# Four T matrices gathered without waits, and three sets of split operands

## What was changed

- The table is laid out with the partition as its outermost axis, so one row of T for one partition (8 KB) is at `p * 100 + token - 1`, and one index per entry serves every gather; a chunk is picked by an offset into the row. One iota is left of four.
- T[0] is gathered in 4 chunks, T[1] in 2, T[2] and T[3] in one piece each, one after the other with no waits between them. Chunk 0 of T[0] is gathered twice: first into the fp32r buffer, with the cast made by the transfer, then as float32.
- The loads of x wait for the issue of gathers (`gather_begun`) in place of their landing.
- There are three sets of split buffers; entry 2 is multiplied chunk by chunk too. Casts and subtractions go by single chunks.
- The sum is written over x in place and stored from there. There are 21 warm-up matmuls in place of 24.

```diff
-CUTS = 2
-WARM_MATMULS = 24
+SLOTS = 3
+BANKS = 2
+WARM_MATMULS = 21
 HALVES = 2
 HALF = N // HALVES
 LAST = BC - 1
-STREAMED = CUTS
-PAIRS = 2
-PAIR = TILES // PAIRS
-assert BC == 4 and STREAMED == 2
+assert BC == 4 and TILES == 4
+PIECES = {0: (1, 1, 1, 1), 1: (2, 2), 2: (4,), 3: (4,)}
...
-    table = nc.dram_tensor("table", [K * P * TILES, D], F32, kind="ExternalInput").ap()
+    table = nc.dram_tensor("table", [P * K, TILES * D], F32, kind="ExternalInput").ap()
     out = nc.dram_tensor("out", [BC, P, TILES, N], F32, kind="ExternalOutput").ap()
-    table_by_half = table.rearrange("r (h n) -> (r h) n", h=HALVES)
-    table_by_pair = table.rearrange("(r c) n -> r (c n)", c=PAIR)
-    table_by_partition = table.rearrange("(r c) n -> r (c n)", c=TILES)
...
         @block.sync
         def _(sp):
             sp.dma_start(token[:], tokens).then_inc(token_loaded, 16)
-            sp.wait_ge(zeros_ready, 1)
-            for c in range(PAIR):
-                sp.dma_start(x_in[0][:, c], x[0, :, c]).then_inc(x_chunk_loaded[c], 16)
-            sp.wait_ge(t_half_loaded[0], 16)
-            sp.dma_start(x_in[0][:, PAIR:], x[0, :, PAIR:]).then_inc(x_pair_loaded[0][1], 16)
-            for h in range(PAIRS):
-                sp.wait_ge(t_chunk_loaded[PAIR + h], 16)
-                pair = slice(h * PAIR, (h + 1) * PAIR)
-                sp.dma_start(x_in[1][:, pair], x[1, :, pair]).then_inc(x_pair_loaded[1][h], 16)
-            sp.wait_ge(t_pair_loaded[1], 16)
-            sp.dma_start(x_in[2][:], x[2]).then_inc(x_loaded[2], 16)
-            sp.wait_ge(t_loaded[2], 16)
-            sp.dma_start(x_in[3][:], x[3]).then_inc(x_loaded[3], 16)
...
             for b in range(LAST):
+                sp.dma_start(out[b], x_in[b][:])._wait_ge(y_ready, (b + 1) * TILES).then_inc(y_stored, 16)
             for m in range(TILES - 1):
-                sp.wait_ge(y_ready, (LAST * TILES + m + 1) * HALVES)
-                sp.dma_start(out[LAST, :, m], y_out[LAST][:, m]).then_inc(y_stored, 16)
-                stores += 1
-            sp.wait_ge(y_ready, BC * TILES * HALVES - 1)
-            sp.dma_start(out[LAST, :, TILES - 1, :HALF], y_out[LAST][:, TILES - 1, :HALF]).then_inc(y_stored, 16)
-            stores += 2
-            sp.wait_ge(y_stored, stores * 16)
+                sp.dma_start(out[LAST, :, m], x_in[LAST][:, m])._wait_ge(
+                    y_ready, LAST * TILES + m + 1).then_inc(y_stored, 16)
+            sp.dma_start(out[LAST, :, TILES - 1, :HALF], x_in[LAST][:, TILES - 1, :HALF])._wait_ge(
+                y_ready, BC * TILES).then_inc(y_stored, 16)
+            sp.wait_ge(y_stored, (LAST + TILES + 1) * 16)
...
         @block.gpsimd
         def _(pool):
-            nc.gpsimd.iota(half_row[:], [[1, HALVES]], base=0, channel_multiplier=TILES * HALVES).then_inc(rows_ready, 1)
-            nc.gpsimd.iota(chunk_row[:], [[1, TILES]], base=0, channel_multiplier=TILES).then_inc(rows_ready, 1)
-            nc.gpsimd.iota(pair_row[:], [[1, PAIRS]], base=0, channel_multiplier=PAIRS).then_inc(rows_ready, 1)
-            nc.gpsimd.iota(partition_row[:], [[0, BC]], base=0, channel_multiplier=1).then_inc(rows_ready, 1)
-            pool.wait_ge(half_index_ready, 1)
-            for h in range(HALVES):
-                pool.indirect_dma_start(
-                    t_in[0][:, 0, h * HALF:(h + 1) * HALF], None, table_by_half,
-                    bass.IndirectOffsetOnAxis(ap=half_index[:, h:h + 1], axis=0)).then_inc(t_half_loaded[h], 16)
-            pool.wait_ge(chunk_index_ready, 1)
-            for c in range(1, TILES):
-                pool.indirect_dma_start(
-                    t_in[0][:, c], None, table,
-                    bass.IndirectOffsetOnAxis(ap=chunk_index[:, c:c + 1], axis=0)).then_inc(t_chunk_loaded[c], 16)
-            pool.wait_ge(pair_index_ready, 1)
-            for h in range(PAIRS):
-                pool.indirect_dma_start(
-                    t_in[1][:, h * PAIR:(h + 1) * PAIR].rearrange("p c n -> p (c n)"), None, table_by_pair,
-                    bass.IndirectOffsetOnAxis(ap=pair_index[:, h:h + 1], axis=0)).then_inc(t_pair_loaded[h], 16)
-            pool.wait_ge(partition_index_ready, 1)
-            pool.wait_ge(x_pair_loaded[1][1], 16)
+            nc.gpsimd.iota(row_number[:], [[0, 1]], base=-1, channel_multiplier=K).then_inc(row_number_ready, 1)
             pool.indirect_dma_start(
-                t_in[2][:].rearrange("p c n -> p (c n)"), None, table_by_partition,
-                bass.IndirectOffsetOnAxis(ap=partition_index[:, 2:3], axis=0)).then_inc(t_loaded[2], 16)
-            pool.wait_ge(x_loaded[2], 16)
-            pool.indirect_dma_start(
-                t_in[3][:].rearrange("p c n -> p (c n)"), None, table_by_partition,
-                bass.IndirectOffsetOnAxis(ap=partition_index[:, 3:4], axis=0)).then_inc(t_loaded[3], 16)
+                t_high[0][:, 0], None, table, bass.IndirectOffsetOnAxis(ap=index[:, 0:1], axis=0),
+                element_offset=0, engine_sem=gather_begun)._wait_ge(index_ready, 1).then_inc(t_high_loaded, 16)
+            for b in range(BC):
+                c = 0
+                for i, chunks in enumerate(PIECES[b]):
+                    gather = pool.indirect_dma_start(
+                        t_in[b][:, c:c + chunks].rearrange("p c n -> p (c n)"), None, table,
+                        bass.IndirectOffsetOnAxis(ap=index[:, b:b + 1], axis=0),
+                        element_offset=c * D, engine_sem=gather_begun)
+                    gather.then_inc(t_loaded[b][i], 16)
+                    c += chunks
...
+            for w in range(WARM_MATMULS):
+                warm = nc.tensor.matmul(y_sum[1][:, 0].rearrange("p (r n) -> p r n", r=N // P), zeros[:],
+                                        zeros[:].unsqueeze(1).broadcast_to([P, N // P, P]), start=True, stop=True)
+                if w == 0:
+                    warm._wait_ge(zeros_ready, 1)
+            def tile(b, m):
+                return y_sum[b % BANKS][:, m]
...
+            pe.wait_ge(x_low_ready, 1)
+            pe.wait_ge(t_high_loaded, 16)
+            for m in range(TILES):
+                nc.tensor.matmul(tile(0, m), t_high[0][:, 0, columns(m)], x_high[0][:, 0], start=True, stop=False)
+                nc.tensor.matmul(tile(0, m), t_high[0][:, 0, columns(m)], x_low[0][:, 0], start=False, stop=False)
+            pe.wait_ge(t_low_ready, 1)
+            for m in range(TILES):
+                nc.tensor.matmul(tile(0, m), t_low[0][:, 0, columns(m)], x_high[0][:, 0], start=False, stop=False)
+            for b in range(LAST):
+                s = b % SLOTS
+                    if b == 0 and c == 0:
+                        continue
+                    chunk = b * TILES + c + 1
+                    pe.wait_ge(x_high_ready, chunk)
+                    pe.wait_ge(t_high_ready, chunk - 1)
+                    for m in range(TILES):
+                        if c == 0 and b >= BANKS:
+                            pe.wait_ge(y_ready, (b - BANKS) * TILES + m + 1)
+                        nc.tensor.matmul(tile(b, m), t_high[s][:, c, columns(m)], x_high[s][:, c],
+                                         start=(c == 0), stop=False)
+                    pe.wait_ge(t_low_ready, chunk)
+                    for m in range(TILES):
+                        nc.tensor.matmul(tile(b, m), t_low[s][:, c, columns(m)], x_high[s][:, c],
+                                         start=False, stop=False)
+                    pe.wait_ge(x_low_ready, chunk)
+                    for m in range(TILES):
+                        last = nc.tensor.matmul(tile(b, m), t_high[s][:, c, columns(m)], x_low[s][:, c],
+                                                start=False, stop=(c == TILES - 1))
+                        if c == TILES - 1:
+                            last.then_inc(product_ready, 1)
+            s = LAST % SLOTS
+            pe.wait_ge(x_low_ready, BC * TILES)
+            pe.wait_ge(t_low_ready, BC * TILES)
+            for m in range(TILES):
+                pe.wait_ge(y_ready, (LAST - BANKS) * TILES + m + 1)
+                parts = HALVES if m == TILES - 1 else 1
+                for part in range(parts):
+                    if part:
+                        pe.wait_ge(y_ready, LAST * TILES)
+                    n = slice(part * N // parts, (part + 1) * N // parts)
+                    bank = y_sum[(LAST + part) % BANKS][:, m, n]
+                    for c in range(TILES):
+                        high = t_high[s][:, c, columns(m)]
+                        low = t_low[s][:, c, columns(m)]
+                        nc.tensor.matmul(bank, low, x_high[s][:, c, n], start=(c == 0), stop=False)
+                        nc.tensor.matmul(bank, high, x_low[s][:, c, n], start=False, stop=False)
+                        last = nc.tensor.matmul(bank, high, x_high[s][:, c, n], start=False, stop=(c == TILES - 1))
+                    last.then_inc(product_ready, 1)
...
+            def cast_x(b, c, loaded):
```

(172 more changed lines are left out.)

83 lines of the change are left out of this document (8 added, 75 removed).

## The computation

```python
# x: (32, 512, 512) float32; L0_cond_T: (100, 512, 512) float32; itok: (32,) int32, 1 to 98
Tb = T[itok - 1]
out = x + einsum('bij,bjk->bik', Tb, x)
```

## The kernel as it stood

| what | value |
|---|---|
| median of 3 runs (lowest to highest) | 69.0 us (66.13 to 69.58) |
| profiled execution: span of its slowest core, core 5 | 67.4 us |
| spans of the 8 cores in it | 61.9 to 67.4 us |
| TensorE matmul busy | 54.9 us (81%) |
| VectorE busy | 30.4 us (45%) |
| ScalarE busy | 18.1 us (27%) |
| GpSimd busy | 10.2 us (15%) |
| read from HBM, written | 8.39 MB, 4.19 MB |

### One profiled run, no edit

The page is one execution under the profiler, slowest core; times in us unless marked ns, Lnnn a source line. Parts: engine busy times, 40 slices in busy tenths (PEclk is TensorE's granted clock), DMA queues, the critical chain, the costliest instruction groups (busy, mean ns, idle before and its releaser), DMA issues.

```text
span 67.4 us, 738 instructions; the slowest of 8 cores (61.9 to 67.4 us)
## 1 busy us (share of the span) xinstructions
PE 54.9 (81%) x228; PEld 41.4 (61%) x228; DVE 30.4 (45%) x46; ACT 18.1 (27%) x23; POOL 10.2 (15%) x17
## 2 busy tenths in 40 slices
PE   1999949990099992799999807999999999999930
PEld 0334338760177880688888506778888888889920
DVE  0130092403190003999807999999804124042320
ACT  1700472130540009920049967900000000000000
POOL 3018777810000000741000000000000000000000
PEclk9999999999955999999999999559999999999999
DMA  0258858998998999319998999694000029604322
GB/s 0 5 15 107 317 122 185 175 117 163 352 262 160 177 384 416 156 19 219 384 243 204 379 364 442 282 418 170 0 0 0 0 97 423 258 10 156 134 100 78
DMA packets 3219, 12.63 MB, mean 187 GB/s; under 512 B 528, under 2 KB 784, under 8 KB 2320
## 3 DMA queue, kind: packets, MB, share of 16 engines
q1 hardware_dynamic: 2160, 8.26, 39.1%
q0 software_dynamic: 912, 4.19, 24.1%
q10 hardware_dynamic: 144, 0.13, 0.6%
HBM read 8.39 MB, written 4.19 MB: 187 GB/s over the span
## 4 chain that ended last, share of the span: by engine, by line
DMA 38%; PE 35%; issue 10%; DVE 7%; POOL 3%; ACT 2%; DVEq 0%; POOLq 0%; ACTq 0%; SPq 0%
DMA x_in<-x 12%; PE y_sum L235 12%; DMA t_in<-table,chunk_index 12%; PE y_sum L236 12%; PE y_sum L237 12%; DMA t_in<-table,partition_index 11%; DMA token<-tokens 3%; DVE x_low L286 3%; DVE t_low L293 2%; POOL t_in L161 2%; ACT t_high L272 2%; POOL t_in L155 1%; DVE y_out L365 1%; DVE half_index L317 0%; DVE matrix L313 0%
## 5 line engine op out<-in xcount | busy, mean ns | idle before, releaser
L235 PE MATMUL y_sum<-x_high,t_low 128*128 128x512 f32 (+1 forms) x36 | 14.0, 388 | 2.3 <-DVE x_low L286 2.3
L286 DVE TENSOR_TENSOR x_low<-x_in,x_high 128x1024 fp32r<-128x1024 f32 (+1 forms) x10 | 9.9, 1006 | 12.6 <-ACT x_high L263 6.1
L200 PE MATMUL y_sum<-x_high,t_high 128*128 128x512 f32 x32 | 9.9, 431 | 5.9 <-ACT t_high L259 3.2
L300 DVE TENSOR_TENSOR y_out<-y_sum,x_in 128x512 f32<-128x512 f32 x15 | 9.8, 684 | 10.4 <-PE y_sum L237 10.4
L236 PE MATMUL y_sum<-x_low,t_high 128*128 128x512 f32 (+1 forms) x36 | 13.8, 384 | 0.0
L237 PE MATMUL y_sum<-x_high,t_high 128*128 128x512 f32 (+1 forms) x36 | 13.7, 381 | 0.0
L293 DVE TENSOR_TENSOR t_low<-t_in,t_high 128x1024 fp32r<-128x1024 f32 (+1 forms) x9 | 9.2, 1042 | 6.8 <-ACT t_high L259 4.3
L200 PEld LDWEIGHTS y_sum<-x_high,t_high 128*128 128x128 f32 x32 | 6.2, 204 | 8.4 <-issue 7.3
L235 PEld LDWEIGHTS y_sum<-x_high,t_low 128*128 128x128 f32 x36 | 7.1, 197 | 4.0 <-issue 2.7
L205 PE MATMUL y_sum<-x_low,t_high 128*128 128x512 f32 x32 | 9.5, 416 | 0.0
L210 PE MATMUL y_sum<-x_high,t_low 128*128 128x512 f32 x32 | 8.7, 390 | 0.0
(11 more groups left out here) (28 smaller groups left out, 17.5 us busy)
## 6 DMA issues: line engine op xcount, KB each, us to landing
out<-y_out SPq DMA_DIRECT2D x3, 1024.0 KB, 4.8
x_in<-x SPq DMA_DIRECT2D x2, 1024.0 KB, 6.7
x_in<-x SPq DMA_DIRECT2D x3, 512.0 KB, 7.5
out<-y_out SPq DMA_DIRECT2D x3, 256.0 KB, 2.5
x_in<-x SPq DMA_DIRECT2D x2, 256.0 KB, 6.2
out<-y_out SPq DMA_DIRECT2D x1, 128.0 KB, 1.8
out<-y_out ACTq DMA_DIRECT2D x1, 128.0 KB, 1.9
t_in<-table,chunk_index POOLq DMA_INDIRECT x3, 8.0
```

Source lines behind the costliest of these rows:

```text
L200: nc.tensor.matmul(y_sum[b][:, m], t_high[b][:, c, m * P:(m + 1) * P], x_high[b][:, c], start=(c == 0), stop=False)
L235: nc.tensor.matmul(bank, low, x_high[s][:, c, columns], start=(c == 0), stop=False)
L286: nc.vector.tensor_tensor(x_low[b % CUTS][:, c:c + tiles], x_in[b][:, c:c + tiles], x_high[b % CUTS][:, c:c + tiles].bitcast(F32), ALU.sub ...
L300: nc.vector.tensor_tensor(y_out[b][:, m], y_sum[b % CUTS][:, m], x_in[b][:, m], ALU.add).then_inc(y_ready, HALVES)
```

## Forecast, written ahead of the run

TensorE's products stay the same, so the gain must come from its gaps and the clock lost after them. 4.0 + 2.0 + 0.5 - 1.3 = 5.2 us, less 0.2 us for stores: 69.0 to 64.0 us, range 61.0 to 67.8.

## Measured

Faster: a run takes 5.0% less time than it did.

The changed kernel takes 64.03 us (median of 4 executions, 62.9 to 65.84), the kernel before 67.78 us on the same chip (4 executions, 66.13 to 69.58). Comparing executions in which no die ran at a lowered clock, the ratio is 0.9495, 95% interval 0.9422 to 0.9569: 5% faster. The profiled execution took 63.16 us.

What follows compares the result with a forecast made beforehand.

Steps and rivals of the forecast that it cites:

- Entry 2: Ahead of T[2] on TensorE: the 2.3 us gap and its 1.7 us of clock go, 4.0 us gained.
- serialised: T[2] and x[2]: the gather of T[2], begun only after x[1] landed, took 7.46 us on the chain of waits.
- The early waits: TensorE's early losses, 4.9 us of gaps and 1.7 us of clock: only about 2 us expected back.
- removing waits adds no bandwidth: DMA engines from 9 to 26 us: already 94 to 96% busy, so only about 2 us of early losses return.
- The first product 0.5 us earlier: Start of the products: skipping the first cast and three of four iotas starts them perhaps 0.5 us earlier.
- The chunk read twice: T[0] chunk gathered twice: adds 256 KB, costing 1.1 to 1.5 us at 174 to 230 GB/s.
- the other side: Gathers: casting transfer or rows 800 KB apart run well below 174 GB/s, giving 71 us; slower by over 2% 0.11.
- The clock: TensorE's half speed after gaps: 0.8, 0.9 and 1.7 us lost, counted with the gaps in 10.6 us altogether.

## Looking back

### Why the prediction was right

The forecast was 64.0 us (61.0 to 67.8), faster, against 69.0 us: 7% less. Measured were 64.03 us against 67.78 us, a ratio of 0.9495 (0.9422 to 0.9569). The direction and the time were right, and so was the place that matters most, entry 2; the gain itself was forecast 2 percentage points too large. That the time was met to 0.03 us is luck: the 69.0 us of the first three executions was above the later median by about as much as the forecast gain was too large.

**The main cause.** The gain comes from entry 2 no longer holding TensorE up. Before, the gather of T[2] waited until x[1] had landed, took 7.46 us, and TensorE then waited for all of entry 2 to be split. The change queues that gather ahead and multiplies entry 2 by chunks from a third set of buffers. With these two parts undone together (each transfer waits again until another has landed, and entry 2 is multiplied only once it is all split) the kernel took 68.31 us, as against 68.28 us for the kernel before on that chip (ratio 0.998, 0.990 to 1.006) and 65.99 us with the change, and TensorE waited 3.1 us ahead of entry 2 on the mean core, where the changed kernel waits for nothing. With only the waits for landing put back that wait was 0.1 us, with only the streaming taken out 1.0 us (part of it for the second half of x[2], which then landed late): in the wait each does most of the work of both. How the time divides between the two stays open, as the changed kernel did not run on the chip of those two. The gain needs the two parts; whether they give it without the rest of the change was not tried.

**Entry 2: 4.0 us forecast (2.3 us of wait, 1.7 us of clock).** Held on the core that it was read from: its wait was 2.33 us, and from 36 to 46 us its granted clock was 0.83 before and 1.00 after. On the mean core entry 2 had less to give, 1.2 us of wait and 0.6 us of clock (mean 0.936 from 36 to 46 us before). Both are gone on every core. (T[2] and x[2] were not serialised, as the forecast has it: the load of x[2] was issued at 22.41 us, ahead of the gather of T[2] at 27.16 us. The wait was for T[2] and its splitting.)

**The early waits: 2 of 6.6 us forecast back.** The size held for the slowest cores: waits up to 31 us were 4.9 us on core 5 before and are 3.2 us on core 0 after. It was too small for the mean core, which got 2.0 us of waits back (3.9 to 1.9 us) and about 1.0 us of clock before 36 us, more than entry 2 gave it. The reason did not hold. The forecast argued that removing waits adds no bandwidth because the DMA engines were at 94 to 96%. That was one core; on the mean core their share from 20 to 27 us was 0.82, and there was room: they moved 269 GB/s before and 362 GB/s after, and with the landing waits put back it was 229 GB/s. Nor was the high share a ceiling where it stood: core 5 before moved 255 GB/s from 20 to 26 us at 0.94, core 0 after 370 GB/s at 0.99. But the early waits don't hang on that rate: with the landing waits back they were 1.4 us, as in the changed kernel (1.3 and 1.9 us on two chips). The row order accounts for 0.5 to 0.8 us of them (3.9 to 3.1 us when the kernel before was given the new order alone, on another chip; 2.1 against 1.4 us and 2.4 against 1.9 us in pairs on one chip). With queueing, streaming and row order all undone they were 2.1 us and not 3.9 us; what is left then, single-chunk casts and subtractions of entry 1 above all, was not tried by itself. And the early waits alone are worth little: with the landing waits back and entry 2 whole they were 1.4 us too, and the time was that of the kernel before, because what they gave was handed back at entry 2 (3.1 us of wait on the mean core, where the kernel before had 1.2 us), whose start is set by when its data is there and split.

**The first product 0.5 us earlier.** Missed. The first gather was issued 1.1 us earlier (3.70 against 4.80 us), but the first product came 0.3 us later on the mean core (9.74 against 9.47 us). The forecast counted only T; TensorE waited there for x, on core 0 1.3 us for the subtraction of its first chunk. The cast of that chunk began at 8.1 us on the mean core, against 7.7 us before. The chunk now comes in one 512 KB transfer with the second, where it had 256 KB of its own, but that is not the whole reason: with the same transfer and the table's old row order the cast began at 7.7 us and the first product came at 9.3 us (two kernels, on two chips), while in five kernels with the new order these were 8.0 to 8.3 us and 9.6 to 9.9 us. So the new order costs the first product about 0.4 us. How is not shown, and the kernel before did not get slower there when it was given the new order alone (9.3 us).

**The chunk read twice: 1.1 to 1.5 us.** The size held. With the chunk gathered once TensorE's waits in entries 0 and 1 were 0.4 us, in place of 1.3 to 1.9 us: 0.9 to 1.5 us. The forecast took this for the time of the bytes; but the extra gather also holds up the issue of every later one by 1.3 us (T[2] at 12.7 in place of 11.4 us), and which of the two costs the time is open.

**Slower gathers from rows 800 KB apart, the other side.** The opposite from 9 to 14 us: all three kernels with rows 8 KB apart moved 192 to 194 GB/s, all with rows 800 KB apart 210 to 262 GB/s. Only the first product came later, as said.

**The clock** was counted as part of the gaps, and on the chip of the result that held: the fewer waits, the less half clock. On another chip the sign turned. The records of the changed kernel there (core 7, the slowest in its profile; the columns are start:end, length, busy time and instructions of TensorE, its weight loads, VectorE, ScalarE and GpSimd, then granted clock, DMA share and GB/s) show

```profile
20.00:27.00 7.00, 5.15 (x17) 3.77 (x16) 3.19 (x5) 3.39 (x7) 0.00 (x0) 0.69 1.00 363
...
30.00:36.00 6.00, 6.00 (x27) 4.94 (x26) 4.78 (x9) 3.17 (x6) 0.00 (x0) 0.92 0.98 329
36.00:46.00 10.00, 10.00 (x41) 8.30 (x40) 8.87 (x15) 4.84 (x10) 0.00 (x0) 0.84 0.38 159
```

a clock of 0.84 with no idle time at all from 36 to 46 us, 41 matmuls where core 0 on the chip of the result ran 46. Over all executions there the mean clock was 0.930 for the kernel before and 0.905 for the changed one. By an estimate from these, 64.7 x 0.070 = 4.5 us and 62.4 x 0.095 = 5.9 us of clock were lost, so 1.4 us of the gain went back; the mean span fell by 2.3 us, where the profiled executions on the chip of the result gave 5.0 us.

### What to carry to other kernels

A transfer whose issue waits for another's landing stands in series with everything behind it; look for the stretch in which the DMA share falls (here 87 GB/s at 21%) just ahead of TensorE's wait, and queue the transfer ahead or consume it in pieces: here one of the two removed most of the wait (3.1 us to 1.0 or 0.1 us). A DMA share near 1 is not a rate at its limit; compare the GB/s of stretches with each other before writing off what more transfers in flight can bring. A second read that saves a cast has to be paid by every transfer queued behind it, and here it cost 0.9 to 1.5 us of TensorE's waits to save 0.2 to 0.3 us. A gain early in a kernel is kept only if the next thing that TensorE needs comes earlier too: here 2.5 us less of early waits (3.9 to 1.4 us, on two chips) gave no time as long as entry 2 started late.

### What the runs showed of the hardware

- The granted clock showed a third level. On core 7 of the changed kernel, on the chip where it was run again, it was 0.81 from 38 to 44 us, with no idle time of TensorE from 24 us on, where core 0 on the chip of the result had 1.00 in the same stretch; four matmuls of 512 columns took 1.05 us in place of 0.91 us.

```profile
38.00:40.00 2.00, 2.00 (x10) 1.64 (x9) 2.00 (x5) 2.00 (x5) 0.00 (x0) 0.81 0.10 41
40.00:42.00 2.00, 2.00 (x9) 1.69 (x8) 2.00 (x4) 0.84 (x2) 0.00 (x0) 0.81 0.95 393
```

The Trainium skill ("TensorE: Matmul & The Clock Gate", section "Seeing it yourself") describes a peak-current limit of 13/16, 1.95 GHz, for a die on which three or more cores run dense matmuls. The trace agrees in the level, 13/16 = 0.81, on this chip, and in its holding for a die: with the landing waits put back, on a third chip, cores 0 to 3 had 0.81 and cores 4 to 7 1.00 from 27 to 36 us. In the profiled execution of the changed kernel on the chip of the result, with eight cores as dense, all eight had 1.00 from 30 to 46 us. Two other executions there had two cores at a mean clock of 0.86 to 0.87, of which no trace shows the levels.
- Rows of a gather 800 KB apart were read faster than rows 8 KB apart: 210 to 262 GB/s against 192 to 194 GB/s from 9 to 14 us, as the mean of the eight cores. In two pairs the kernels differ in nothing else but how the index is made: 192 against 222 GB/s on one chip, and 192 against 210 GB/s with each kernel on a chip of its own. On a third chip it was 194 against 242 GB/s, between kernels that differ in this alone up to 27 us. What in the memory makes the difference was not tried.
- On all eight cores at once the rate from 20 to 27 us was 344 to 378 GB/s in the changed kernel, with gathers and loads queued together, and 228 to 295 GB/s in the kernel before, with each waiting for the other to land. Over all kernels the eight-core means were 348 to 362 GB/s with queueing and 229 to 274 GB/s with waits.
- An indirect gather of 128 rows kept GpSimd busy for 0.94 to 1.10 us and was followed by 0.30 us before the next, for pieces of 2, 4 and 8 KB per row alike (changed kernel, core 0).
